# Cross-attention: where the causal mask is applied, when the shift is issued, and how far the value products lag

## What was changed

- The mask moves from the scores in PSUM to the probabilities in SBUF, one round (three half-rounds) later on VectorE: `copy_predicated` takes, for a masked key, the exponential of the masked bias less the row's maximum. These come from added products of 56 columns (`sel_low`) in the half-rounds with g = 0 and g = 1, and the exponential of those is 1,008 columns wide instead of 896.
- `shift` is issued right after `keys`, ahead of `values`, and no longer waits for the mask; `values` of g = 2 do.
- The first product of `keys` is issued between the two of `maxima_scores`.
- The values lag 4 or 5 half-rounds instead of 3 or 4; the ring of probabilities has 6 slots instead of 4. Sets of values by g: one, none, two, as before.
- The turned maxima are made by an fp32r product with the identity into free columns of the values' bank, at the end of half-rounds 5 and 11, instead of a transpose into a bank of the ring at the start of 4 and 10.

```diff
-MU = (4, HR - 2)
+MU = (5, HR - 1)
+LAG = 4
...
-            if h in MU:
-                units.append((par, h, "m"))
...
-        pT = sb("probsT", [KT, 4, 2, RG * PR])
+        pT = sb("probsT", [KT, 6, 2, RG * PR + T])
...
+                for c, part in ((2, -8192.0), (3, MASKED + 8192.0)):
+                    nc.gpsimd.memset(nh[:].bitcast(F32).rearrange("p (r c) -> p r c", c=32)[:, :, c:c + 1],
+                                     part).then_inc(s_k, 1)
...
                 def shift(i, par, h):
...
-                    if g == NU - 1:
-                        pe.wait_ge(s_tm, i * 8 + par * 4 + h // NU + 1)
                     for j in range(PG):
                         rows = slice(32 * (PG * rr + j), 32 * (PG * rr + j) + 32)
+                        if g < 2:
+
+                            nc.tensor.matmul(ps[0:KT, 2 * (h % 2) + j, EC:EC + T], sel_low[rows, :],
+                                             mT[rows, k, g * T:(g + 1) * T], start=False, stop=True,
+                                             skip_group_check=True)
                         nc.tensor.matmul(ps[0:KT, 2 * (h % 2) + j, 0:RG * PR], sel[rows, :],
...
                                 if j == 0 and half_round(h)[2] == NU - 1:
-                                    mask(i, par, h)
+                                    if h >= NU:
+                                        mask(i, par, h - NU)
+                                    elif not (first and par == 0):
+                                        mask(i - 1 + par, 1 - par, HR + h - NU)
...
-                            if h in MU and not (last_body and par == 1 and h == MU[1]):
-                                turn_max(i, par, h, first)
...
-                            if not (last_body and par == 1 and h >= LEAD):
-                                for j in range(PG):
-                                    maxima_scores(i, par, h, j, first)
...
-                            keys(i, par, h)
-                            for back in ((3,), (), (4, 3))[h % NU]:
+                            scored = not (last_body and par == 1 and h >= LEAD)
+                            if scored:
+                                maxima_scores(i, par, h, 0, first)
+                            keys(i, par, h, range(1))
+                            if scored:
+                                maxima_scores(i, par, h, 1, first)
+                            keys(i, par, h, range(1, 4))
+                            shift(i, par, h)
+                            for back in ((LAG,), (), (LAG + 1, LAG))[h % NU]:
                                 if h >= back:
                                     values(i, par, h - back)
                                 elif not (first and par == 0):
                                     values(i - 1 + par, 1 - par, HR + h - back)
-                            shift(i, par, h)
+                            if h in MU and not (last_body and par == 1 and h == MU[1]):
+                                turn_max(i, par, h)
```

More of the change, by code:

```diff
@@ L46 @@
 for _name, _width in (("ident", P), ("head", HB), ("head2", 2), ("causal", T), ("tail", TAIL), ("last_keys", PR),
-                      ("row_start", 1), ("sel", 1), ("cos", D), ("sin", D), ("pick0", P), ("pick_step", P),
+                      ("row_start", 1), ("sel", 1), ("sel_low", 1), ("cos", D), ("sin", D), ("pick0", P), ("pick_step", P),
                       ("pick1", P), ("weight_rows", 2), ("iota", E), ("grp", CG)):
@@ L73, in constants @@
     put("sel", (row[:, None] % 32 < 2).astype(np.float32))
+    put("sel_low", (row[:, None] % 32 < 4).astype(np.float32))
     half = DH // 2
@@ L542, in cross_attention @@
         sel = sb("sel32", [P, KT], F32R)
-        fill = sb("fill", [P, 1])
+        sel_low = sb("sel_masked", [P, KT], F32R)
+        one = sb("ident_rounded", [PR, PR], F32R)
         seen = sb("seen", [P, 1])
@@ L558, in cross_attention @@
         s_mp, s_mT = sem("m_turned"), sem("mT_ready")
-        s_st, s_tm, s_ma, s_ex = sem("last_keys_scored"), sem("last_keys_masked"), sem("shifted"), sem("exp_ready")
+        s_tm, s_ma, s_ex = sem("last_keys_masked"), sem("shifted"), sem("exp_ready")
         s_pv, s_aT, s_at = sem("attended"), sem("aT_ready"), sem("attended_turned")
@@ L563, in cross_attention @@
         UB, O = 4, 7
+        MC = 2 * PG * T
+        EC = RG * PR
         with nc.Block() as block:
@@ L587, in _ @@
                 pool.wait_ge(s_k, 3)
+                for c, part in ((2, -8192.0), (3, MASKED + 8192.0)):
+                    nc.gpsimd.memset(nh[:].bitcast(F32).rearrange("p (r c) -> p r c", c=32)[:, :, c:c + 1],
+                                     part).then_inc(s_k, 1)
+                pool.wait_ge(s_k, 5)
                 nat = cN[:].rearrange("p (a t h d) -> p a t h d", a=2, t=NT, d=DH)
@@ L666, in bank_free @@
                     par, h, kind = UNITS[m]
-                    if kind == "m":
-                        pe.wait_ge(s_mT, (i - back) * 4 + par * 2 + MU.index(h) + 2)
-                    elif kind == "f":
+                    if kind == "f":
                         pe.wait_ge(s_y0, i - back)
@@ L689, in maxima_scores, with turn_max @@
                                      ).then_inc(s_u[j], 1)
-                def turn_max(i, par, h, first=False, begun=0):
-                    bank = bank_free(i, (par, h, "m"), first, begun)
+                def turn_max(i, par, h):
                     pe.wait_ge(s_lo, i * 4 + par * 2 + MU.index(h) + 2)
-                    nc.tensor.transpose(ps[:, bank, 0:PR], nh[:].bitcast(F32), cst[0:PR, 0:PR]).then_inc(s_mp, 1)
+                    nc.tensor.matmul(ps[:, O, MC:MC + PR], nh[:], one[:], start=(i == -1), stop=True,
+                                     skip_group_check=True).then_inc(s_mp, 1)
                 def finish(i, bank):
@@ L703, in finish, with keys @@
                     last.then_inc(s_at, 1)
-                def keys(i, par, h):
+                def keys(i, par, h, tiles):
                     k, rr, g = half_round(h)
-                    if not (isinstance(i, int) and i == 0 and par == 0 and h < 2):
+                    if tiles[0] == 0 and not (i == 0 and par == 0 and h < 2):
                         pe.wait_ge(s_ex, i * 2 * HR + par * HR + h - 1)
-                    for t in range(4):
+                    for t in tiles:
                         for j in range(PG):
@@ L714, in keys @@
                             at = (g * 4 + t) * KT
-                            last = nc.tensor.matmul(
+                            nc.tensor.matmul(
                                 ps[0:KT, 2 * (h % 2) + j, t * PR:(t + 1) * PR], cT[rows, par, k, at:at + KT],
@@ L718, in keys @@
                                 skip_group_check=True)
-                            if g == NU - 1 and t == 3:
-                                last.then_inc(s_st, 1)
                 def shift(i, par, h):
@@ L738, in values @@
                     pe.wait_ge(s_ex, i * 2 * HR + par * HR + h + 1)
+                    if g == NU - 1:
+                        pe.wait_ge(s_tm, i * 8 + par * 4 + h // NU + 1)
+                    if h + LAG in (MU[0] + 1, HR) and (i, par, h) != (NB, 1, HR - LAG):
+                        pe.wait_ge(s_mT, i * 4 + par * 2 + (h + LAG) // (2 * NU) + 1)
                     if h < NU:
@@ L747, in values @@
                                 ps[32 * c:32 * c + 32, O, (2 * k + rr) * T:(2 * k + rr + 1) * T], w,
-                                pT[:, h % 4, c // 2, t * PR + c % 2 * T:t * PR + (c % 2 + 1) * T],
+                                pT[:, h % 6, c // 2, t * PR + c % 2 * T:t * PR + (c % 2 + 1) * T],
                                 start=(g == 0 and t == 0), stop=(g == NU - 1 and t == 3), skip_group_check=True)
@@ L754, in body @@
                         for h in range(HR):
-                            if h in MU and not (last_body and par == 1 and h == MU[1]):
-                                turn_max(i, par, h, first)
                             if (par, h) == (0, FIN) and not first:
                                 finish(i - 1, bank_free(i, (0, FIN, "f")))
-                            if not (last_body and par == 1 and h >= LEAD):
-                                for j in range(PG):
-                                    maxima_scores(i, par, h, j, first)
-                            if par == 0 and h == 0:
-                                if first:
-                                    pe.wait_ge(s_sel, 2)
-                            keys(i, par, h)
-                            for back in ((3,), (), (4, 3))[h % NU]:
+                            scored = not (last_body and par == 1 and h >= LEAD)
[7 more added lines that the diff above has]
+                            for back in ((LAG,), (), (LAG + 1, LAG))[h % NU]:
                                 if h >= back:
@@ L770, in body @@
                                     values(i - 1 + par, 1 - par, HR + h - back)
-                            shift(i, par, h)
```

(45 more changed lines are left out.)

## The computation

```python
scores = einsum('bhqd,bhkd->bhqk', qh, kh) / sqrt(hd)       # 56 queries x 1500 keys
causal = arange(Sk)[None, :] <= arange(Sq)[:, None] + (Sk - Sq)
scores = where(causal, scores, -10000.0)                    # touches the last 55 keys only
attn = softmax(scores, axis=-1)
out = einsum('bhqk,bhkd->bhqd', attn, vh)
x = layernorm(x + out)
```

## The kernel as it stood

| | before |
|---|---|
| time, median of 3 runs | 1419.98 us (1419.23 to 1424.6) |
| the profiled execution's own time, its span | 1425.01 us, 1423.2 us |
| busy: TensorE matmul, weight load | 91%, 63% |
| busy: VectorE, ScalarE, GpSimd | 57%, 34%, 28% |
| cross-attention, 300 to 1000 us: TensorE, VectorE, ScalarE | 97 to 98%, 67 to 69%, 42 to 44% |
| granted TensorE clock there | 1.00 |

### One profiled run, no edit

The page is one execution under the profiler, slowest core; times in us unless marked ns, Lnnn a source line. Parts: engine busy times, 40 slices in busy tenths (PEclk is TensorE's granted clock), DMA queues, the critical chain, the costliest instruction groups (busy, mean ns, idle before and its releaser), DMA issues. The chain is left out here.

```text
span 1423.2 us, 53389 instructions
## 1 busy us (share of the span) xinstructions
PE 1291.4 (91%) x23132; PEld 898.1 (63%) x23132; DVE 811.5 (57%) x2118; ACT 487.7 (34%) x716; POOL 396.2 (28%) x838
## 2 busy tenths in 40 slices
PE   5576749999999999999999999999998799999997
PEld 2344435777777777777777777777777644545443
DVE  1577745666666666666667666676665212232323
ACT  2133321444444444444444444444443322121210
POOL 0645432211311222221231222113111044343433
PEclk9777775999999999999999999999998899999999
DMA  7300001334343343343344334344344000000000
GB/s 222 101 0 0 0 0 42 98 105 122 113 120 112 113 129 93 125 125 101 116 120 119 103 123 121 96 129 120 105 140 84 2 1 0 1 14 1 13 0 27
DMA packets 72124, 112.41 MB, mean 79 GB/s; under 512 B 8828, under 2 KB 62332, under 8 KB 71932
## 3 DMA queue, kind: packets, MB, share of 16 engines
q1 hardware_dynamic: 71932, 109.39, 25.9%
HBM read 107.55 MB, written 1.84 MB: 77 GB/s over the span
## 5 line engine op out<-in xcount | busy, mean ns | idle before, releaser
L803 DVE TENSOR_REDUCE mx<-ps 112x1 f32<-112x500 f32 (+1 forms) x768 | 489.4, 652 | 202.6 <-PE ps L686 200.9
L686 PE MATMUL ps<-ctxT,qbd 32*112 32x500 f32 x1536 | 581.7, 635 | 20.4 <-POOL ctx_ones L645 8.3
L909 ACT ACTIVATE probsT<-ps 125x896 f32<-125x896 f32 x384 | 352.2, 917 | 470.5 <-PE ps L731 465.0
L715 PE MATMUL ps<-qbd,ctxT 32*125 32x112 f32 x6144 | 435.9, 281 | 0.5 <-issue 0.5
L715 PEld LDWEIGHTS ps<-qbd,ctxT 32*125 32x125 f32 x6144 | 377.1, 187 | 3.0 <-issue 1.4
L686 PEld LDWEIGHTS ps<-ctxT,qbd 32*112 32x112 f32 x1536 | 185.6, 175 | 159.6 <-DVE mx L803 85.1
L746 PE MATMUL ps<-probsT,ctx_ones 125*32 125x56 f32 x12288 | 207.4, 216 | 3.1 <-issue 2.9
L746 PEld LDWEIGHTS ps<-probsT,ctx_ones 125*32 125x32 f32 x12288 | 168.6, 111 | 31.9 <-issue 4.4
L731 PE MATMUL ps<-mT,sel 32*125 32x448 f32 x768 | 179.1, 462 | 1.1 <-DVE ps L824 0.7
L1343 DVE TENSOR_TENSOR gated<-silu,ps 128x448 f32<-128x448 f32 x48 | 29.7, 618 | 181.0 <-ACT silu L1249 181.0
L602 POOL TENSOR_TENSOR nm_split<-nm,unit 112x4 fp32r<-112x4 f32 x64 | 13.3, 207 | 399.3 <-DVE nm L814 397.9
(11 more groups left out here) (132 smaller groups left out, 1133.3 us busy)
## 6 DMA issues: line engine op xcount, KB each, us to landing
ctxT<-in_ctxT SPq DMA_DIRECT2D x64, 750.0 KB, 7.0
ctxN<-in_ctx SPq DMA_DIRECT2D x32, 1500.0 KB
xT<-in_xT SPq DMA_DIRECT2D x1, 1792.0 KB, 9.2
X<-in_x SPq DMA_DIRECT2D x2, 896.0 KB
out<-out_rows SPq DMA_DIRECT2D x32, 56.0 KB
w<-in_w13T SPq DMA_DIRECT2D x1, 1536.0 KB, 8.0
b<-in_b13T SPq DMA_DIRECT2D x8, 96.0 KB, 8.0
w<-in_w2T SPq DMA_DIRECT2D x1, 768.0 KB, 9.6
```

What stands on the lines that cost most here:

```text
L686: nc.tensor.matmul(ps[0:PR, bank, 0:UN], qbd[rows, npar, k, :, :].rearrange("p h n -> p (h n)"), cT[rows, npar, k, u * UN:(u + 1) * UN], s ...
L715: last = nc.tensor.matmul(ps[0:KT, 2 * (h % 2) + j, t * PR:(t + 1) * PR], cT[rows, par, k, at:at + KT], qbd[rows, par, k, :, :].rearrange( ...
L803: nc.vector.reduce_max(mx[:, p, u:u + 1], ps[0:PR, bank, 0:free], AX.X).then_inc(s_mx, 1)
L909: nc.scalar.activation(pT[:, h % 4, :, :], ps[0:KT, bank:bank + 2, 0:RG * PR], ACT.Exp).then_inc(s_ex, 1)
```

## A guess before measuring

TensorE and VectorE waiting for each other in a loop were taken as the bound; per round 0.6 (mask), 0.1 (turned maxima) and 0.2 (shift) less 0.2 (added products) give 0.7 us, times 128, 90 us: 1330 us, range 1290 to 1390.

## On the chip

Run time went down by 5.2%.

The changed kernel takes 1345.62 us (1342.85 to 1347.82) against 1420.99 us: a ratio of 0.9484, 95% interval 0.9463 to 0.9506, or 75.4 us less.

What follows compares the result with a forecast made beforehand.

Steps and rivals of the forecast that it cites:

- TensorE is held up in spite of its 98%: Cross-attention: TensorE reads over 97% busy, but its weight loads wait for VectorE, 0.94 us a round at maxima products.
- With the mask's wait out of the loop: Maxima products' loads: the 0.22 us wait goes, the 0.66 us one shrinks to about 0.35; 0.6 us a round less.
- The turned maxima leave the ring: Transpose of the maxima: it no longer takes one of the ring's three banks, worth 0.1 us a round.
- The shift ahead of the values: TensorE's order: shift runs beside the maxima's tail, no longer overlapping the next half-round's maxima; 0.2 us a round gained.
- Added products: TensorE: four products of 56 columns a round, 57 ns streaming each; two pairs with loads cost an estimated 0.2 us.
- the sum: All terms together for each round of cross-attention: 0.7 us less, times 128 rounds, 90 us.
- The rival of the prediction: TensorE's columns set the pace, stalls lie under streaming; net cost 0.2 us a round, 1446 us; chance of slower 0.10.

## Review

### Why the prediction's time held, and which of its terms did not

The row maxima come from score products of their own (the maxima products), which TensorE writes into a ring of three PSUM banks and VectorE reduces; a round is three half-rounds, and the kernel has 128. The main cause of the 75 us is that TensorE and VectorE, both working their queues in order, stand less for work that the other can't have ready yet: TensorE's weight loads waited for VectorE 1.24 us a round before and 0.60 after. Three places made it up. First, the product that turns the row maxima stood on TensorE just behind the reduction and GpSimd's split that feed it: issued at the start of half-rounds 4 and 10 again, all else changed, the kernel took 1386.93 us, 41.3 us more, with 0.61 us of waiting each time, twice in a batch's 12 half-rounds. Second, VectorE stood for the last keys before it could mask: with that mask put back (the added products out, and the shift of each third half-round late, as it must be then) it took 1378.46 us, 33 us more, and 46 us more than the changed kernel with only those products out, VectorE waiting for the keys 67.8 us in 700 again (68.0 before). Third, TensorE's wait for a ring bank has two of the eight key products put ahead of it: with them behind it again the kernel took 1369.9 us, 24 us more. None is the whole: the new mask alone gained 22.6 us, as TensorE then waited longer for the turned maxima (0.57 us each instead of 0.37) and the added products cost time. The parts taken back singly (41, 33, 24 and, for the shift, 14 us) add to more than 75 us, so they are not independent: taking one wait away can lengthen another, as the mask did with the turned maxima.

**TensorE is held up in spite of its 98%: right.** Its loads' waits put down to VectorE fell from 1.24 to 0.60 us a round, and the round from 6.84 to 6.25 us, with the matmul's busy share hardly changed (97.6% of these 700 us before, 96.8% after). That the two falls, 0.64 and 0.59, are so near is in part chance: idle time ahead of the value products' loads grew by 0.25 us a round (0.22 to 0.47).

**With the mask's wait out of the loop, of the two waits of a maxima product for a ring bank the one behind the mask (0.22 us) goes and the other (0.66 us) shrinks to about 0.35: the first nearly right, the second right in its size, mostly by luck.** The one behind the mask fell from 29.7 us in 700 to 5.0 with only the mask changed, and to 12.4 in the full change, where it stayed in 28 of 112 rounds. The other measures 0.37 us (41.0 us in 111 times), but the mask did not bring it there by itself: with only the mask changed it was 0.52 us (54.7 us in 106 times), and with all of the change but the key products between the maxima products 0.68 us (72.9 us in 108 times). What takes it from there to 0.37 are two key products issued ahead of it, which gained 24.3 us, and for which the prediction had no term. Where 0.6 us a round was counted for the mask, the waits for ring banks fell by 0.37 us with only the mask changed (0.94 to 0.57) and by 0.46 in all (0.94 to 0.48). The Trainium skill, Perfetto Trace Analysis, Optimization Strategy, says that a gap which repeats on the engine that should be busy can mean too little PSUM for the next tile; the 0.37 us once a round fits that, but no run here had a fourth bank.

**The turned maxima leave the ring, worth 0.1 us a round: this step failed, in its reason and its size.** It counted the ring's bank alone. For the wait before, 18.8 us in 51 times or 0.18 us a round, the profile names VectorE's reduction, which looks like a wait for a bank; but in one turn there that reduction and GpSimd's split end 0.01 us apart (604.13 and 604.12), in one with the bank and the early place put back 0.06 us (609.17 and 609.23). In the ring but late, the kernel lost 11.3 us (0.09 us a round); off the ring but early, 41.3 us (0.32). So the bank is worth about what was counted where the place is late, and the place, which had no term, most of the rest. It also grew in weight as the other waits went: 0.18 us a round of waiting in the kernel before, 0.31 in the changed kernel with the early place.

**The shift ahead of the values, 0.2 us a round gained: about half, and for another reason.** Put back alone it cost 14.4 us, 0.11 us a round. What the late shift brought, by the profile, is 36.2 us in 700 of keys waiting for a late exponential to leave their banks, where none was listed with the early shift; the prediction had reasoned from products that overlap.

**Added products, 0.2 us a round lost: half.** Without them and the wider exponentials the kernel took 1332.28 us, 13.3 us or 0.10 us a round less. They take about 0.2 us of TensorE's loads (4.95 us busy a round with them, 4.75 without), and by the waits half of it lies in TensorE's wait for a ring bank (0.59 us a round without them, 0.48 with them).

So the sum, 0.7 us a round against 0.59 measured, came near partly by luck, with terms that were off both ways: the stalls, the shift and the products were each counted too large, the turned maxima much too small, and the key products between the maxima not at all. The rival of the prediction, in which TensorE's columns set the pace and the kernel gets slower, is refuted: 512 more products went through in 75 us less.

### What to carry to other kernels

On an in-order engine, an instruction whose input comes through a chain of other engines belongs behind enough work that doesn't need it; look when the last link of that chain ends, not only at the releaser that the profile names, if two end together. When one of several waits is taken away, look at the others again: the next in the loop may take the gain, and parts tried alone will not add up. In a wait that stays, independent work issued ahead of it came at no cost here: the wait ended at the same time, 1.86 us after the round's earlier load, with that work and without.

### What the runs showed of the hardware

After the change the loads of the value products wait 51.9 us in 229 times for nothing that a semaphore explains, 0.21 us each in the round shown; before, it was 0.7 us in all (with the gaps too short to be listed, 52.3 us after and 22.7 before). These loads fill 125 rows of the array, the products ahead of them use row groups of 32. In the round shown the load starts at 610.19, 0.08 us before the shift's products end by the profile (609.82 and 0.45 us). Before, the value loads followed the key products in the same manner (load at 600.52, products ending at 599.99 + 0.60 = 600.59), but key loads had run until 600.41 and left little of a gap. So the wait looks like the end of a long product, of 448 columns, that now stands ahead of the change of shape. With the shift put back behind the values this held in part: the product that turns the maxima, a load of 112 rows and 128 columns that then follows the shift, waited 0.21 us each time (11.8 us in 55 times, with nothing listed in the changed kernel), while the value loads' waits fell to 29.3 us in 88 times and not to nothing. The Trainium skill, TensorEngine Tiling (Array Packing), Key Properties, says that changing the tiling mode drains TensorE; these rows agree, with the next load 0.07 to 0.08 us ahead of the modelled end both times, but no run here has the drain by itself.

A second thing not expected: a product of 56 columns has a mean of 265 ns by the profile, one of 448 columns 442 ns, and four of the short ones cost a round 0.10 us. The duration of a short product in the trace, 1.06 us for four, is mostly overlapped and is not its price; even with the time that TensorE would else have waited, the four took about 0.2 us.
